# A perceiver block: another order of the attention steps on TensorE and VectorE

**Trace summary.** The page is one execution under the profiler, slowest core; times in us unless marked ns, Lnnn a source line. Parts: engine busy times, 40 slices in busy tenths (PEclk is TensorE's granted clock), DMA queues, the critical chain, the costliest instruction groups (busy, mean ns, idle before and its releaser), DMA issues.

```text
span 101.9 us, 1790 instructions; the slowest of 8 cores (99.5 to 101.9 us)
## 1 busy us (share of the span) xinstructions
PE 89.8 (88%) x656; PEld 75.6 (74%) x656; DVE 64.8 (64%) x151; ACT 56.3 (55%) x131; POOL 32.4 (32%) x37
## 2 busy tenths in 40 slices
PE   5947889949999988999999999776988999999990
PEld 1227789839999978999888855453658998889980
DVE  1431293596588799988537567495947880586551
ACT  5200340946368966899999210349389942564530
POOL 3000779923231999900000063599000000000000
PEclk9999999995899999999999999999999999999999
DMA  2399998999998356000000000000000000000001
GB/s 58 59 316 291 311 302 253 359 380 299 259 386 230 61 135 281 32 0 6 0 0 0 0 0 0 0 6 0 0 0 0 0 0 0 0 6 0 0 0 51
DMA packets 4025, 10.40 MB, mean 102 GB/s; under 512 B 561, under 2 KB 1330, under 8 KB 3506
## 3 DMA queue, kind: packets, MB, share of 16 engines
q1 hardware_dynamic: 4018, 10.30, 32.4%
HBM read 10.17 MB, written 0.13 MB: 101 GB/s over the span
## 4 chain that ended last, share of the span: by engine, by line
PE 67%; DVE 17%; DMA 6%; ACT 5%; issue 2%; SPq 0%; DVEq 0%
PE ps L401 22%; PE ps L681 7%; DMA wq<-in_wq 6%; PE ps L613 6%; PE ps L393 4%; PE ps L528 4%; PE ps L634 3%; PE ps L486 3%; PE ps L394 3%; PE ps L443 3%; DVE probs L961 3%; DVE qk_lo L945 2%; DVE driven L1062 2%; PE ps L408 2%; PE ps L708 2%
## 5 line engine op out<-in xcount | busy, mean ns | idle before, releaser
L978 DVE SCALAR_TENSOR_TENSOR zT<-last_probs,rows,ps 128x256 f32<-128x256 f32 x16 | 7.0, 476 | 5.9 <-PE ps L401 5.9
L742 ACT ACTIVATE probs<-ps,neg_max 128x257 f32<-128x257 f32 x16 | 7.8, 490 | 4.9 <-DVE neg_max L952 4.8
L733 ACT CAST qk_hi<-ps 128x512 fp32r<-128x512 f32 x8 | 4.2, 601 | 11.2 <-PE ps L443 11.2
L408 PE MATMUL ps<-idle 128*128 128x512 bf16 x24 | 8.1, 482 | 1.2 <-DVE idle L901 1.2
L613 PE MATMUL ps<-driven,tri_b 128*128 128x256 f32 x32 | 7.7, 384 | 1.5 <-DVE driven L1062 1.5
L613 PEld LDWEIGHTS ps<-driven,tri_b 128*128 128x128 f32 x32 | 5.8, 190 | 3.8 <-issue 3.2
L681 PE MATMUL ps<-h,w 128*128 128x256 f32 x64 | 8.2, 283 | 0.1
L681 PEld LDWEIGHTS ps<-h,w 128*128 128x128 f32 x64 | 7.7, 188 | 0.4 <-DVE h L1109 0.3
L401 PE MATMUL ps<-ctxT_hi,qk_hi 128*128 128x258 f32 x32 | 7.5, 317 | 0.4 <-DVE qk_lo L945 0.3
L961 DVE TENSOR_SCALAR probs<-probs,inv_sum 128x257 f32<-128x257 f32 x16 | 7.1, 489 | 0.3
L312 POOL TENSOR_TENSOR ctx_lo<-ctx_raw,ctx_hi 128x512 fp32r<-128x512 f32 x4 | 5.1, 1285 | 6.0 <-ACT ctx_hi L769 5.8
(11 more groups left out here) (151 smaller groups left out, 232.1 us busy)
## 6 DMA issues: line engine op xcount, KB each, us to landing
ctxT_raw<-in_ctxT SPq DMA_DIRECT2D x4, 258.0 KB, 9.5
wq<-in_wq SPq DMA_DIRECT2D x2, 512.0 KB, 7.4
wkT<-in_wk SPq DMA_DIRECT2D x2, 512.0 KB, 8.3
ctx_raw<-in_ctx SPq DMA_DIRECT2D x4, 256.0 KB, 10.6
wv<-in_wv SPq DMA_DIRECT2D x1, 1024.0 KB, 14.6
wo<-in_wo SPq DMA_DIRECT2D x1, 1024.0 KB, 16.8
k<-in_k SPq DMA_DIRECT2D x1, 1024.0 KB, 17.4
a_rows<-in_a_rows SPq DMA_DIRECT2D x1, 1024.0 KB, 8.1
```

The costliest lines, as they stand in the source:

```text
L408: pe.matmul(bank(b), idle[:, 0:P], idle[:], start=True, stop=True)
L742: last = act.activation(probs[u % PB][:, gi, 0:SK], bank(2 * (u % 2) + gi, SK), ACT.Exp, bias=neg_max[:, u % PB, gi:gi + 1], accum_out=row ...
L978: last = dve.scalar_tensor_tensor(zT[:, c, half * H // 2:(half + 1) * H // 2, b * L:(b + 1) * L], last_probs[u % 2][:].rearrange("p (h q) ...
```

**Starting point.**

| what | before |
|---|---|
| time, median of 3 runs | 105.03 us (104.32 to 106.34) |
| the profiled execution | 103.63 us |
| its span on the slowest core (core 2) | 101.9 us |
| TensorE matmul, busy | 89.8 us (88%) |
| VectorE, busy | 64.8 us (64%) |
| ScalarE, busy | 56.3 us (55%) |
| GpSimd, busy | 32.4 us (32%) |

**Reference program.**

```python
def _L0_xattn_ref(query, key, value, Wq, bq, Wk, bk, Wv, bv, Wo, bo):
    ...
    q = (query @ Wq + bq).reshape(B, Sq, N_HEADS, HEAD_DIM).transpose(0, 2, 1, 3)
    k = (key @ Wk + bk).reshape(B, Sk, N_HEADS, HEAD_DIM).transpose(0, 2, 1, 3)
    v = (value @ Wv + bv).reshape(B, Sk, N_HEADS, HEAD_DIM).transpose(0, 2, 1, 3)
    scores = jnp.einsum('bhqd,bhkd->bhqk', q, k) / np.sqrt(HEAD_DIM).astype(np.float32)
    probs = jax.nn.softmax(scores, axis=-1)
    z = jnp.einsum('bhqk,bhkd->bhqd', probs, v)
    z = z.transpose(0, 2, 1, 3).reshape(B, Sq, N_HEADS * HEAD_DIM)
    return z @ Wo + bo
...
x = x + _L0_xattn_ref(_layernorm(x, axis=-1), ctx_1024, ctx_1024, ...)
x = x + _L0_attn_ref(_layernorm(x, axis=-1), ...)
x = x + _L0_ffn_ref(_layernorm(x, axis=-1), ...)
```

**Change tried.** TensorE's loop makes the turning of unit s - 1 before the context product of unit s - 2, no longer after it. VectorE's loop makes the low parts of unit s - 1 before it adds the last key of unit s - 2, no longer after it. No instruction is added or removed.

```diff
@@ -538,9 +538,9 @@
             query_keys(3)
             for s in range(1, UNITS):
                 scores(s)
+                turn_probs(s - 1)
                 if s >= 2:
                     weighted_context(s - 2)
-                turn_probs(s - 1)
             pe.wait_ge(sig["wv_in"], 16)
             values(0)
             turn_probs(UNITS - 1)
@@ -1011,8 +1011,8 @@
             normalise(1)
             for s in range(2, UNITS):
                 maxima(s)
+                probs_low(s - 1)
                 add_last_key(s - 2)
-                probs_low(s - 1)
                 normalise(s)
             values_copy(0, 4, 2)
             probs_low(UNITS - 1)
```

**After the run.** Slower: a run takes 3.2% more time than it did.

| what | before | after |
|---|---|---|
| time, median | 105.19 us (10 runs) | 108.96 us (9 runs) |
| ratio after / before | 1 | 1.0324 (95% interval 1.022 to 1.0428) |
| span of the profiled execution, slowest core | 101.9 us (core 2) | 106.6 us (core 1) |
| turning 0 to turning 7, core 0 | 25.01 us | 29.40 us |
| turning 7 to the end, core 0 | 53.3 us | 53.3 us |

A forecast was written before the change was run, and what follows sets the result against it. TensorE was taken as the limit at 3.54 us a step; a ring of 3.76 us plus some 0.1 us of handovers, about 3.86 us, closing five times, loses about 1.6 us: 106.6 us, range 105.0 to 108.0.

The forecast's parts named there:

- Slower, through a ring: Attention steps: turning, context, last key, reciprocal and normalising close a ring through TensorE and VectorE, losing about 1.6 us.
- about 0.74 us of idle: TensorE in the attention steps: the one wait on record, before a turning behind a normalisation of 2.50 us.
- The ring's length: Attention round: turning 0.66, context 1.44, last key 0.87, reciprocal 0.17, normalising 0.62 us; with handovers about 3.86 us.
- The first turning: Attention loop: the ring was counted as closing five times, units 2 to 6, with no term for the turning of unit 1.
- Slow normalisations: Attention: the normalisation of 2.50 us delays a turning, whose wait can grow by up to 1.44 us, partly covered by five rounds.
- The other side: Attention: shifted normalisation no longer meets GpSimd's long instruction, 0.74 us wait vanishes, handovers overlap: about 104.2 us; over 2% faster 0.04.

**Why the prediction was wrong in size.**

**The main cause.** Before, TensorE set the pace of the attention, a round of turning (the transposes of a unit's probabilities), context and scores in 3.5 us, with one wait of 0.75 us for a slow normalisation (core 0). The new orders put two rings of waits around it, chains whose last piece in a round releases the first piece of the next, and both are longer than that. The first goes over turning, context, last key, normalisation and next turning, in 3.98 us. The second runs on VectorE and ScalarE alone, over maxima, exponential, high part, low part, last key, normalisation and next maxima. It took 3.84 us in a round without a slow normalisation, with the last key moved behind the normalisation so that the first ring was open. In the changed kernel the first ring, the longer one, is the chain of waits of the slowest core from 30 to 50 us.

GpSimd was kept quiet by taking the low parts of two batch entries early, from another entry's data, and putting its later work behind the last normalisation. The new orders then took 106.43 us against 103.54 us for the old ones (on two chips on which the kernel before took 105.45 and 105.44 us). With both rings opened, TensorE's new order kept and GpSimd quiet, the turnings were back at 3.5 us and the kernel took 104.38 us. That shows the rings as the main cause, and clears TensorE's order by itself but for one wait at its beginning. On a full-clock core the stretch from the turning of unit 0 to that of unit 7 grew by 4.4 us, from 25.01 to 29.40 us: 3.1 us of it stay with GpSimd quiet, and 1.3 us come from normalisations that GpSimd slows.

**Slower, through a ring: right.** The prediction said that nothing is removed, that TensorE had only about 0.74 us of idle to win, and that turning, context, last key and normalisation close a ring. The chain of after shows exactly these pieces. The forecast was 106.6 us (105.0 to 108.0); 108.96 us lies outside, by 1.0 us, and a loss of over 2% had a chance of 0.34, against 0.62 for a time within 2%.

**The ring's length: right in its parts, short in one.** Forecast 3.86 us, measured 3.98 us. The sum took the turning at 0.66 us, as it was when TensorE came to it straight from other work (0.44 + 0.22 us); behind a wait the same transposes took 0.66 + 0.22 us. Those are lengths in the chain of waits. Five rounds thus cost 0.44 to 0.46 us each, 2.2 to 2.3 us, not 1.6 us.

**The first turning: missed.** The forecast counted the ring's extra time five times, from unit 2 on. The turning of unit 1 used to follow a context product too, and now waits for its normalisation as well: 0.6 us where GpSimd was quiet and both rings were open, and the transposes behind the wait take 0.22 us more again (2.3 + 0.6 + 0.2 = 3.1 us). In all, with GpSimd quiet, the stretch from turning 0 to turning 7 took 27.00 us with the new orders and 23.91 us with the old: 3.1 us for the two orders.

**Slow normalisations: mis-sized.** The prediction let one normalisation, the one of 2.50 us, grow its wait by up to 1.44 us, and thought part of it covered; in the time that it forecast, 1.6 us over the kernel before, this stands at nothing. In after that one (unit 4) shrank to 0.80 us on a full-clock core, but those of units 2, 3 and 5 took 1.38, 1.40 and 1.28 us, against 0.62 us undisturbed, and each of the four lay on the path. They are 2.4 us over their undisturbed length, and they cost 2.4 us (29.40 us with GpSimd at work, 27.00 us with it quiet). In the kernel before, two normalisations, of 2.51 and 0.93 us, were 2.2 us over it, but GpSimd cost 1.1 us (25.01 against 23.91 us): half was hidden in the slack that the change took away. The net is 1.3 us, and 3.1 + 1.3 = 4.4 us is the loss of that core; the ratio gives 105.19 x 0.0324 = 3.4 us for the slowest core, with an interval of 2.3 to 4.5 us.

In after, on that core, the slow pairs of normalisations of units 2 and 3 ended 0.42 and 0.41 us after the GpSimd instruction beside them, not much over the 0.35 us that a single one takes undisturbed. Here the Trainium skill bears on the row: its page "SBUF — State Buffer", section "SBUF: two separate sides", says that GpSimd shares one pair of ports with VectorE's operations in a two-port mode or with two SBUF inputs (the latter only where GpSimd reads SBUF), as an exclusive lock, so that whichever starts second blocks until the other's whole instruction is over. The trace agrees with such a block: the same normalisation took 1.29 us beside GpSimd's weight conversion and bias sum and 0.62 us with GpSimd quiet; in which mode it ran no run here shows.

**The second ring: not seen.** The prediction gave the low parts, which the change puts in front of the last key, no term: of VectorE it looked only at the last key ahead of the normalisation. That step failed. With VectorE's part alone, and TensorE in its old order, the kernel took 109.43 us, ratio 1.0442; with the last key moved behind the normalisation, which opens the ring through the context product, it still took 108.17 us. The last key is 0.87 us of work that used to run while ScalarE took an exponential and copied the high part. With the low part in front, VectorE stood idle for 0.90 us in each of six rounds of the changed kernel. VectorE's 3.1 us of work per round (0.68 + 0.76 + 0.87 + 0.16 + 0.62) became a ring of 3.84 us, over TensorE's 3.5 us, so a late normalisation stays late even with the first ring open. How much of the 109.43 us is this ring and how much is slowed normalisations stays open: on a full-clock core of that run four of them took 3.3 us more than undisturbed.

**The other side.** The prediction's way to a faster time, that the old wait of 0.74 us vanishes, did happen in the old order with GpSimd quiet (103.54 us), but not by this change.

**What to carry to other kernels.**

Before reordering, write down for each engine what its next instruction waits for, and close the loops: a round takes the longest of every ring of waits, also of one that the changed engine isn't in. In an in-order queue, work that can run while another engine prepares an input is worth most in front of the instruction that waits for that input. Swapping the two takes no work away, and here it still left 0.90 us of idle time in every round. When slack in front of a consumer goes, disturbances that it used to hide are paid in full, so price them all and not only the largest: here 2.2 us of slowing cost 1.1 us before, and 2.4 us cost 2.4 us after.

**What the runs showed of the hardware.**

The four transposes of a turning took 0.44 us of the chain of waits behind other matmuls and 0.66 us behind a wait for another engine. One pair of normalisations of 128x257 elements took from 0.62 us, with GpSimd quiet, to 2.50 us beside it; maxima, low parts and last key, which read PSUM, stayed within 0.02 us of their length in the same rounds.
